# Attention scores: one zero-padded product for two heads, or two products on 64 rows each

**Profile.** One profiled execution on the slowest core, in us unless ns is written; L12 is line 12 of the kernel. 1 busy time (PEld: TensorE's weight loads), 2 busy tenths in 40 slices (PEclk: granted clock), 3 DMA queues, 4 the chain that ended last, 5 costly groups with the idle time before them and its releaser, 6 DMA issues. The chain is left out here.

```text
span 1398.2 us, 20977 instructions
## 1 busy us (share of the span) xinstructions
PE 1057.3 (76%) x5553; PEld 804.5 (58%) x5553; DVE 981.5 (70%) x2969; ACT 634.4 (45%) x1105; POOL 889.2 (64%) x602
## 2 busy tenths in 40 slices
PE   7222209995566658999999987997899999987897
PEld 4000008995455547777777763555777777774554
DVE  6777406775444458999989972666999989993565
ACT  2222103442222227766766752325776767663332
POOL 1777763444777749899898960007988888990000
PEclk9555558997555559999999997998999999998899
DMA  9931117873222200000000000000000000000001
GB/s 269 267 105 50 52 46 197 247 247 114 53 51 53 53 16 1 1 0 0 0 0 0 0 1 0 0 0 1 1 1 0 0 0 0 0 1 0 8 23 30
DMA packets 82607, 66.08 MB, mean 47 GB/s; under 512 B 21394, under 2 KB 69756, under 8 KB 82556
## 3 DMA queue, kind: packets, MB, share of 16 engines
q1 hardware_dynamic: 74220, 48.49, 12.3%
q0 software_dynamic: 8192, 16.76, 4.4%
q10 hardware_dynamic: 144, 0.25, 0.1%
HBM read 33.84 MB, written 31.65 MB: 47 GB/s over the span
## 5 line engine op out<-in xcount | busy, mean ns | idle before, releaser
L957 POOL TENSOR_TENSOR at_rn<-at_ss,at_minus_half 128x16 f32<-128x16 f32 x64 | 242.3, 3786 | 57.2 <-DVE at_ss L1203 54.7
L288 POOL DMA_INDIRECT xbuf<-ds_x1tok,ds_dest x128 | 129.4, 1011 | 74.3 <-issue 40.3
L773 POOL DMA_INDIRECT rc_rows<-obuf,r_ix x128 | 123.9, 968 | 48.3 <-issue 38.7
L966 POOL TENSOR_TENSOR at_qn<-at_t 128x1024 f32<-128x1024 f32 x62 | 148.5, 2396 | 0.0
L1025 PE MATMUL at_p_s<-at_kT,at_qT 128*128 128x256 f32 x512 | 136.8, 390 | 7.6 <-ACT at_kT L1135 4.2
L970 POOL TENSOR_TENSOR at_qn<-at_qn,at_rn 128x1024 f32<-128x1024 f32 x62 | 135.9, 2193 | 8.9
L1042 PEld LDWEIGHTS at_p_o<-at_vaug,at_prT 128*128 128x128 f32 x1024 | 129.4, 192 | 14.0 <-ACT at_prT L1146 9.2
L1141 ACT ACTIVATE at_pr<-at_sm 128x512 f32<-128x512 f32 x128 | 80.7, 630 | 124.0 <-DVE at_sm L1239 123.0
L1042 PE MATMUL at_p_o<-at_vaug,at_prT 128*128 128x65 f32 x1024 | 129.9, 270 | 7.4 <-ACT at_prT L1146 4.1
L1232 DVE CUSTOM_DVE_ANT_0 at_sm<-at_p_s,r_mask 128x128 f32<-128x128 f32 x512 | 117.3, 283 | 22.6 <-issue 22.4
L1377 POOL TENSOR_TENSOR ff_rs<-ff_vs,ff_minus_half 128x4 f32<-128x4 f32 x16 | 16.1, 1008 | 147.2 <-DVE ff_vs L1496 147.2
(11 more groups left out here) (218 smaller groups left out, 2690.6 us busy)
## 6 DMA issues: line engine op xcount, KB each, us to landing
xbuf<-ds_zero SPq DMA_DIRECT2D x5, 2048.0 KB, 17.3
ex_xe<-xbuf SPq DMA_DIRECT2D x32, 320.0 KB, 3.2
obuf<-ex_oe SPq DMA_DIRECT2D x32, 320.0 KB, 2.3
ex_we<-in_L_ffn_w SPq DMA_DIRECT2D x96, 64.0 KB, 2.6
ds_xtok<-in_x SPq DMA_DIRECT2D x4, 512.0 KB, 6.3
xbuf<-ds_x1tok,ds_dest POOLq DMA_INDIRECT x128
r_xc<-in_x SPq DMA_DIRECT2D x4, 512.0 KB
rc_rows<-obuf,r_ix POOLq DMA_INDIRECT x128, 2.5
```

The source lines that it names most:

```text
L288: pool.indirect_dma_start(xbuf, bass.IndirectOffsetOnAxis(ap=dest[:, b, k:k + 1], axis=0), x1tok[:, b, :], None, bounds_check=SLOTS - 1, o ...
L773: pool.indirect_dma_start(rows[:, u, k, :], None, obuf, bass.IndirectOffsetOnAxis(ap=r.ix[:, c, k:k + 1], axis=0)).then_inc(s_g[u], 16)
L957: pool.tensor_tensor(rn[:, u, :], ss[:, u, :], minus_half[:, :], ALU.pow).then_inc(s_rn, 1)
L966: pool.tensor_tensor(qn[:, u, :], t1[:, u, :], t2[:, u, :], ALU.add).then_inc(s_add, 1)
```

**Starting point.**

- time, median of 3 runs: 1400.56 us (1395.35 to 1403.23)
- span of the profiled execution: 1398.2 us
- first attention phase, within about: 490 to 840 us
- second attention phase, within about: 945 to 1240 us
- busy, share of span: TensorE / its weight loads: 76% / 58%
- busy: VectorE / ScalarE / GpSimd: 70% / 45% / 64%

**Computes.**

```python
h = shift_token(x)
q, k, v = jnp.split(h @ wqkv, 3, axis=-1)            # 8 heads of 64
q, k = l2norm(q) * qs, l2norm(k) * ksc
q, k = rotary_xpos(q, k)
sim = 8.0 * einsum('bhid,bhjd->bhij', q, k)          # masked outside the window
o = softmax(sim) @ v
x = x + o @ wo
```

**Modification.** The scores of a head are computed by a product of its own, from its 64 rows of `qT` and `kT` and 128 columns. Even heads (rows 0 to 63) write `p_s[0]`, odd heads (rows 64 to 127) `p_s[1]`, and they alternate in the order of issue. So `LO` now means the even heads and `HI` the odd ones; `scores(b)` issues both sets at the head of the turn, and the separate `scores(b, HI)` in the middle of it is gone. `kT` is half as large, filled by one copy over 128 partitions, and not zeroed. The values read and the outputs written are indexed by the new sets.

```diff
-        kT = kit.sb("kT", [128, 4, 2, N])
+        kT = kit.sb("kT", [128, 4, N])
...
-            pool.memset(kT[:, :, :, :], 0.0).then_inc(s_zero, 1)
...
-            def scores(b, r):
+            def scores(b):
                 wait(pe, s_Tqc, b + 1)
-                wait(pe, s_Tkc, 2 * b + 2)
-                wait(pe, s_mx[r], b)
-                for c in range(2):
-                    m = pe.matmul(p_s[r][:, 256 * c:256 * c + 256], qT[:, 2 * r + c, :],
-                                  kT[:, 2 * r + c, :, :].rearrange("p j n -> p (j n)"), start=True, stop=True)
-                m.then_inc(s_S[r], 1)
+                wait(pe, s_Tkc, b + 1)
+                for r in range(2):
+                    wait(pe, s_mx[r], b)
+                for c in range(4):
+                    for r in range(2):
+                        rows = slice(DH * r, DH * r + DH)
+                        m = pe.matmul(p_s[r][:, 128 * c:128 * c + 128], qT[rows, c, :], kT[rows, c, :],
+                                      start=True, stop=True)
+                        if c == 3:
+                            m.then_inc(s_S[r], 1)
...
-                    m = pe.matmul(p_o[:, (DH + 1) * j:(DH + 1) * (j + 1)], prT[r][:, j, :], vaug[:, u, 4 * r + j, :],
+                    m = pe.matmul(p_o[:, (DH + 1) * j:(DH + 1) * (j + 1)], prT[r][:, j, :], vaug[:, u, 2 * j + r, :],
...
-                    scores(b, LO)
+                    scores(b)
...
                     transpose_p(b, LO)
-                    scores(b, HI)
...
-                for j in range(2):
-                    half = slice(64 * j, 64 * j + 64)
-                    act.activation(kT[half, :, j, :], p_t[1][half, :].rearrange("p (c n) -> p c n", c=4),
-                                   ACT.Copy).then_inc(s_Tkc, 1)
+                act.activation(kT[:, :, :].rearrange("p c n -> p (c n)"), p_t[1][:, :], ACT.Copy).then_inc(s_Tkc, 1)
...
-                dve.tensor_tensor(on[:, 4 * r:4 * r + 4, :], ov[:, :, 0:DH], rinv[:, r, :, None].to_broadcast([N, 4, DH]),
+                dve.tensor_tensor(on[:, :, :].rearrange("p (c r) d -> p r c d", r=2)[:, r, :, :], ov[:, :, 0:DH], rinv[:, r, :, None].to_broadcast([N, 4, DH]),
```

More of the change, by code:

```diff
@@ L930, in attention_phase @@
         p_o = kit.ps("p_o", [128, 512])
-        s_zero, s_one = kit.sem("zero"), kit.sem("one")
+        s_one = kit.sem("one")
         (s_hh, s_h, s_qk, s_v, s_raw, s_vc, s_sq, s_sum, s_ss, s_t1, s_t2, s_rn, s_add, s_qn, s_Tq, s_Tk, s_Tqc, s_Tkc, s_oT,
@@ L1031, in transpose_p @@
                 if r == HI:
-                    wait(pe, s_Tkc, 2 * b + (4 if exists(b + 1) else 2))
+                    wait(pe, s_Tkc, b + (2 if exists(b + 1) else 1))
                 for j in range(4):
@@ L1153, in _ @@
             act.wait_ge(s_one, 2)
-            act.wait_ge(s_zero, 1)
             for b in range(3):
```

**Outcome.** The kernel now needs 0.67% more time.

The changed kernel took 1407.56 us (median of 9 runs, 1400.99 to 1416.02), the kernel before 1398.46 us (9 runs, 1393.64 to 1403.23) in the same job: a ratio of 1.0067, with a 95% interval of 1.0045 to 1.0089. It is about 9 us slower. The execution that was profiled is the quickest of the nine, with a span of 1399.2 us, so its trace shows the cause in a mild form.

The account below looks back on a forecast made before the run. VectorE and GpSimd, each busy about 126 of 140 us, were taken to nearly fill the attention phases. About 0.1 us gained per batch, 5 us over 64, less an unpriced shape cost, led to 1399 us, range 1386 to 1445.

Parts of the forecast that it names:

- the removed work lies off VectorE's path: Attention phases: ScalarE's second key copy, half of 1.20 us, and the mid-turn HI scores, 1.08 us, do not hold VectorE.
- the two halves of the array taking turns: Scores: fourteen records take 1.75 us, 0.67 more per batch, 43 us, giving 1443 us; slower by over 0.5% had chance 0.38.
- LO would end 0.1 us earlier: Head of turn: halves working together end LO after 1.00 us against 1.08, gaining about 0.1 us per batch, 5 us total.
- the slack that it was said to lack: Attention phases: VectorE, busy about 126 of 140 us, has no slack to absorb 0.67 us more in each of 64 batches.
- a cost of the changed shape that no row priced: Score products: changing the array's shape costs an unknown amount, to be taken off the 5 us gain.
- GpSimd caps any gain: Attention phases: 0.3 us VectorE waits and a nearly full GpSimd limit gain to about 0.3 us in 64 batches, 19 us.

**Why the prediction was wrong.**

The main cause: the change left TensorE with about 1 us less work per batch at a place where nobody waits for it, and TensorE, idler, fell to the 1.2 GHz level now and then inside the attention phases, where it held 2.4 GHz in the profile before. The profile after shows four such falls of 6.8 us, each with a group of four batches that took 41.4 to 41.6 us instead of 39.8. With work of the same size that nobody reads put back there, and everything else of the change kept, the profile shows none of them, and the kernel took 1393.57 us instead of 1407.56: 14 us of the median. The executions near that median were not profiled; that all of the 14 us are falls of the clock is inferred from the profiled pair, where slow groups hold 6.8 of 7.2 us. Conversely, the old kernel with most of that work cut out, and nothing else of the change, took 1418.83 us against 1398.39.

The forecast was 1399 us, a slight gain at most, with a range of 1386 to 1445; the measured 1407.56 us lies in the range, but the kernel is slower by 0.67% (interval 0.45 to 0.89%), on the other side of no change. The largest of the three chances, 0.38, stood on slower by over 0.5%, which came true; that is luck, as is the range, since the slow side was put down to a cause that did not act. Point by point:

- That the removed work lies off VectorE's path (the HI scores, 1.03 us in the profile and counted as 1.08) was right, and the step that failed is what was made of it: work that nobody waits for was counted as free to remove, at a cost of nothing. Without it the clock fell. Where the clock fell for 6.8 us, the eight output products took 1.80 us instead of 1.00 and the scores 2.08 instead of 1.16; both lie on VectorE's path, and a group of four batches took 41.4 to 41.6 us instead of 39.8.
- That a slower kernel, at 1443 us, would come from the two halves of the array taking turns was wrong in its mechanism and its size. The halves do work at the same time, as the prediction held likelier: sixteen alternating records take 1.16 us, and the same records with each half's eight in a row take 1.71, while LO's are done equally soon in both orders (VectorE masks LO 1.20 us after the first score record). And with each half's eight in a row the kernel was faster than the changed one, 1395.09 us. Fourteen records taking turns were priced at 1.75 us by the 0.125 us of short full-height records; all sixteen took less than that even in a row.
- That LO would end 0.1 us earlier and each batch gain that was wrong. Eight steps of 0.125 us, 1.00 us, were counted for it; LO's last record ends with HI's, 1.16 us after the first starts, against 1.08 for LO alone before. VectorE's wait for it rose from 0.28 to 0.45 us in three batches of four, and still a group at the full clock takes 39.8 us in both kernels: VectorE had the slack that it was said to lack. (How 5 us of gain became a forecast of 1399 us, 1.6 below the 1400.56 us known then, rests on a cost of the changed shape that no row priced; none shows in the whole groups.) GpSimd is the reason in three turns of four: its root starts about 0.1 to 0.2 us after its previous instruction. In the fourth it waits 2.65 us for VectorE, before and after, while VectorE waits for the scores, 2.2 to 2.3 us each time.
- That GpSimd caps any gain was right, though the cap was put at 19 us and the groups gained nothing. With the work put back, the changed kernel is faster than the kernel before by 0.37% (interval 0.18 to 0.55%), about 5 us. That is the gain that was worked out, by luck, as it comes from another place: in the profiles of the two kernels the attention phases, from the start of the first to the start of the last instruction on their tiles, take 343.4 and 344.6 us before against 341.3 and 341.6, while the whole groups within are equal. So it comes at the phases' starts (about 1 us) and ends (about 4 us); the phases lie at 508 to 852 us and 944 to 1289 us before, later than the rough bounds given. Which part brings it (the one copy of the keys, the scores issued together, the memset of 0.95 us that is gone) was not tried, and the clock may have a share: in the second phase it is at 0.50 for 3.3 us near the start before, which the other kernel does not have, and for 10.2 us near the end against 6.6.

The fall of the clock is not the same in every execution. The nine of the changed kernel have mean granted clocks from 0.847 (1400.99 us) to 0.831 (1415.19 us); the ten with the work put back lie between 0.853 and 0.856, and between 1392.30 and 1396.84 us. The kernel before has a spread too, from 0.859 (1395.74 us) to 0.847 (1404.69 us) in the 19 executions beside the experiments, which left no trace; whether the clock of its slower ones fell inside the phases is not known.

The Trainium skill says in "TensorE: Matmul & The Clock Gate", section "What's actually happening", that the throttled state is the default and activity releases it, with half rate and full rate as the two levels. The traces here agree with both levels (0.50 and 1.00). The Trainium skill's page "TensorEngine Tiling (Array Packing)", section "Key Properties", says that different tiles of the array can load weights and multiply in parallel; the traces here agree: LO's records are done equally soon with the other half's between them and without.

**What to carry to other kernels.**

Before taking work from TensorE, ask whether anyone waits for it. If nobody does, the removal can gain nothing in the loop, and it lengthens an idle gap, which cost the clock here now and then; price that by what stands on the critical path at half speed. Where a neighbouring engine holds the loop, a cheap test is to put products that nobody reads into the gap, here worth 14 us of the median, and only then to judge the change itself.

**What the hardware showed that was not expected.**

- No long pause was needed. TensorE fell to half the clock after two waits of 1.00 and 0.83 us between bursts of work. The same two waits mostly passed without a fall: over 140 us of the second phase (1020 to 1160 us) they came again and again, with TensorE busy for 121.28 us, and the clock stayed at 1.00.
- One fall costs less than its length suggests: 6.8 us at half the clock stretched a group by 1.6 to 1.7 us, while GpSimd and VectorE worked on (for 5.7 to 6.0 and 4.1 to 4.4 us of the 6.8). In the old kernel with fewer HI scores, falls of 3.4 us stretched their groups as much, to 41.4 us.
- Two 64-row halves did not slow each other: eight records of one half, with eight of the other between them, took 1.16 us, and VectorE could mask the first half's scores 1.20 us after their start with the other half's records between them or behind them. In a row the sixteen took 1.71 us, less than twice 1.16, so the second half started before the first was done.
